# GpSimd's scale, offset and final sum in a graph kernel's node stage: groups of four row tiles instead of pairs

## The edit

GpSimd's three operations take a whole group (128x1024) at a time. Its step for a group scales it, sums the group two before, and offsets the scaled group. `A` and `C` are repeated over four row tiles instead of two. The semaphores `bn_h_ready` and `summed` count groups instead of pairs.

```diff
-        A_rows = sb("A_rows", [P, 2, D])
-        C_rows = sb("C_rows", [P, 2, D])
+        A_rows = sb("A_rows", [P, ROWS, D])
+        C_rows = sb("C_rows", [P, ROWS, D])
...
             def nodes3(group, turn, b):
-                sp.wait_ge(summed, group * 2 + 2)
+                sp.wait_ge(summed, group + 1)
...
-            def scale_rows(p):
-                pool.wait_ge(h3T_ready, p.index + 1)
-                h = hs[0:p.parts, p.slot, p.j0:p.j1, :]
-                nc.gpsimd.tensor_tensor(h, h, A_rows[0:p.parts, 0:p.rows, :], ALU.mult).then_inc(bn_scaled, 1)
...
-            def pair(p):
-                if p.shifted(1).there:
-                    scale_rows(p.shifted(1))
-                if p.shifted(-3).there:
-                    finish(p.shifted(-3))
-                if p.shifted(1).there:
-                    shift_rows(p.shifted(1))
...
+            def scale_rows(group, b):
+                pool.wait_ge(h3T_ready, group * 2 + 2)
+                n_p, n_r = size(group)
+                h = rows_of(group, hs, b)
+                nc.gpsimd.tensor_tensor(h, h, A_rows[0:n_p, 0:n_r, :], ALU.mult).then_inc(bn_scaled, 1)
+
+            def shift_rows(group, b):
+                pool.wait_ge(bn_scaled, group + 1)
...
+                nc.gpsimd.tensor_tensor(h, h, C_rows[0:n_p, 0:n_r, :], ALU.add).then_inc(bn_h_ready, 1)
+
+            def finish(group, turn, b):
+                pool.wait_ge(mixed, group * 2 + 2)
+                before(pool, out_stored[b % 2], turn * 2 + b // 2, 1, 16)
+                n_p, n_r = size(group)
+                nc.gpsimd.tensor_tensor(results[b % 2][0:n_p, 0:n_r, :], rows_of(group, hs, b), rows_of(group, xs, b),
+                                        ALU.add).then_inc(summed, 1)
+
+            def nodes3(group, turn, b):
+                scale_rows(group, b)
+                if not (isinstance(group, int) and group < 2):
+                    finish(group - 2, turn - (b < 2), (b - 2) % SLOTS)
+                shift_rows(group, b)
+            over_groups3(pool, nodes3)
+            for group in range(GROUPS - 2, GROUPS):
+                finish(group, group // SLOTS, group % SLOTS)
...
-                for j in range(2):
+                for j in range(ROWS):
                     nc.scalar.copy(A_rows[:, j, :], rows_ps[:, 0:D])
...
             def relu3(p):
                 act.wait_ge(x3_in[p.slot], p.turn * 16 + 16)
-                before(act, summed, p.index, 2 * SLOTS)
+                if p.q == 0:
+                    before(act, summed, p.group, SLOTS)
...
-                dve.wait_ge(bn_h_ready, p.index + 1)
+                dve.wait_ge(bn_h_ready, p.group + 1)
```

More of the change, by code:

```diff
@@ L497, in _, with rows_of @@
[L497 to L501, removed]
+            def rows_of(group, buffer, b):
+                n_p, n_r = size(group)
+                return buffer[0:n_p, b, 0:n_r, :]
+            def scale_rows(group, b):
[3 more added lines that the diff above has]
+                nc.gpsimd.tensor_tensor(h, h, A_rows[0:n_p, 0:n_r, :], ALU.mult).then_inc(bn_scaled, 1)
```

## What the kernel has to compute

```python
h = relu(layernorm(x))                                # per row
feat = h
hb = (h - mean0(h)) * rsqrt(var0(h) + eps) * gamma + beta   # per column: h * A + C
a_in  = segment_sum((hb @ W_in + b_in)[src] * iw, dst)
a_out = segment_sum((hb @ W_out + b_out)[dst] * ow, src)
xi = concat(a_in, a_out) @ W_x2i + b_x2i              # "pre" in the kernel
hh = hb @ W_h2h                                       # "own product"
gate = sigmoid(xi[:, :256] + hh[:, :256])
new = tanh(xi[:, 256:] + hh[:, 256:])
out = x + new + gate * (hb - new)
```

## Where the time went without the edit

| what | value |
|---|---|
| median of 3 runs | 2520.37 us (2517.18 to 2520.85) |
| the profiled execution | 2520.93 us, span 2519.2 us |
| node stage 1940 to 2519 us, busy of 579 us | TensorE 566.88, VectorE 545.21, ScalarE 387.07, GpSimd 573.02 |
| granted TensorE clock, share of DMA, node stage | 0.99, 0.77 |
| pairs from 2100 to 2400 us | 80, so 3.75 us for a pair |
| TensorE's distance from one pair's transposes to the next, at 2252 us | 3.69 us |
| start to start of one matmul of the own product, at 2253 us | 0.23 us |
| VectorE's five operations of a step, start to start without waits, at 2252 us | 3.53 us |
| one ReLU of a pair (two activations), one tanh of a pair | 1.09 us, 1.00 us |
| median from issue to landing: load of `x`, load of `pre`, store | 5.0 us, 6.9 us, 4.8 us |

### Its profile

The page is one execution under the profiler, slowest core; times in us unless marked ns, Lnnn a source line. Parts: engine busy times, 40 slices in busy tenths (PEclk is TensorE's granted clock), DMA queues, the critical chain, the costliest instruction groups (busy, mean ns, idle before and its releaser), DMA issues.

```text
span 2519.2 us, 43529 instructions
## 1 busy us (share of the span) xinstructions
PE 2202.0 (87%) x10237; PEld 1675.7 (67%) x10237; DVE 2131.4 (85%) x7509; ACT 1548.2 (61%) x3058; POOL 1804.4 (72%) x1496
## 2 busy tenths in 40 slices
PE   3555555899999999999999999999999999999998
PEld 1444343666766676667667666767788888878886
DVE  3888887888888888888888888887799999999998
ACT  1666654566666666666666666666666666666665
POOL 3111111677777777777777777776899999999999
PEclk9555555999999999999999999999999999999999
DMA  8999994577777777777777777777778787787776
GB/s 333 397 397 400 397 399 183 121 116 117 116 119 116 118 118 115 117 118 117 117 116 117 118 116 118 118 115 104 222 280 286 274 284 278 277 285 273 282 282 222
DMA packets 147618, 516.21 MB, mean 205 GB/s; under 512 B 20844, under 2 KB 21624, under 8 KB 122616
## 3 DMA queue, kind: packets, MB, share of 16 engines
q0 software_dynamic: 90336, 259.32, 49.1%
q1 hardware_dynamic: 57240, 256.43, 28.5%
HBM read 258.68 MB, written 256.98 MB: 205 GB/s over the span
## 4 chain that ended last, share of the span: by engine, by line
DVE 25%; issue 21%; ACT 21%; POOL 20%; DMA 9%; PE 2%; DVEq 1%; ACTq 1%; SPq 1%; POOLq 0%
POOL hs L476 9%; POOL hs L481 9%; ACT g L584 8%; DMA xs<-in_x 8%; DVE e_stats L803 6%; DVE out_lo L790 4%; ACT gT_hi L596 4%; DVE gT_lo L781 4%; ACT in_hi L559 4%; DVE ln_stats L722 2%; DVE e_mv L811 2%; ACT hs L512 2%; ACT s_hi L591 2%; POOL g L487 2%; DVE moved L859 1%
## 5 line engine op out<-in xcount | busy, mean ns | idle before, releaser
L458 POOL DMA_INDIRECT pre_gates<-pres,rows_u x392 | 620.1, 1582 | 210.8 <-issue 139.3
L444 POOL DMA_INDIRECT pres<-in_x,gather_cols x392 | 385.4, 983 | 168.3 <-issue 62.7
L512 ACT ACTIVATE hs<-xs,ln_b,ln_r 128x256 f32<-128x256 f32 (+1 forms) x782 | 416.1, 592 | 69.3 <-DMA xs<-in_x 69.1
L991 PE MATMUL psum<-ident,hs 128*128 128x128 f32 (+1 forms) x782 | 191.3, 426 | 186.1 <-ACT hs L512 185.9
L1023 PE MATMUL psum<-M_hi,gT_hi 128*128 128x512 f32 x784 | 326.3, 416 | 0.0
L1023 PE MATMUL psum<-Wh_hi,gT_hi 128*128 128x512 f32 (+1 forms) x782 | 310.9, 398 | 0.0
L1025 PE MATMUL psum<-M_hi,gT_lo 128*128 128x512 f32 x784 | 310.7, 396 | 0.0
L1024 PE MATMUL psum<-Wh_lo,gT_hi 128*128 128x512 f32 (+1 forms) x782 | 309.0, 395 | 0.0
L1024 PE MATMUL psum<-M_lo,gT_hi 128*128 128x512 f32 x784 | 308.8, 394 | 0.0
L1025 PE MATMUL psum<-Wh_hi,gT_lo 128*128 128x512 f32 (+1 forms) x782 | 307.7, 393 | 0.0
L991 PEld LDWEIGHTS psum<-ident,hs 128*128 128x128 f32 (+1 forms) x782 | 153.1, 223 | 224.7 <-issue 157.9
(11 more groups left out here) (148 smaller groups left out, 5376.5 us busy)
## 6 DMA issues: line engine op xcount, KB each, us to landing
pre_gates<-pres POOLq DMA_DIRECT2D x98, 1024.0 KB, 7.7
xs<-in_x SPq DMA_DIRECT2D x194, 512.0 KB, 5.0
pres<-pre_gates SPq DMA_DIRECT2D x97, 1024.0 KB, 6.9
out<-g SPq DMA_DIRECT2D x97, 512.0 KB, 4.8
pres<-in_x,gather_cols POOLq DMA_INDIRECT x392, 3.6
pre_gates<-pres,rows_u POOLq DMA_INDIRECT x392, 4.8
Wx<-in_L_gnn_W_x2i POOLq DMA_DIRECT2D x2, 512.0 KB, 8.5
xs<-in_x SPq DMA_DIRECT2D x2, 336.0 KB, 4.3
```

The lines of the kernel that those rows point to most:

```text
L444: nc.gpsimd.indirect_dma_start(out=xg[d][t % SLOTS], out_offset=None, in_=x, in_offset=bass.IndirectOffsetOnAxis(ap=gather_cols[:, t, d:d ...
L458: nc.gpsimd.indirect_dma_start(out=pre, out_offset=bass.IndirectOffsetOnAxis(ap=rows_u[:, t % SLOTS, d:d + 1], axis=0), in_=pre_new[d][t % ...
L512: ins = nc.scalar.activation(hs[0:n_p, b, j, :], xs[0:n_p, b, j, :], ACT.Relu, bias=ln_b[0:n_p, bass.ds(group, 1), j], scale=ln_r[0:n_p, b ...
L991: ins = transpose(hT_ps1[b][c][:, j * n_p:(j + 1) * n_p], hs[0:n_p, b, j, c * P:(c + 1) * P], ident[0:n_p, 0:n_p])
```

## Measured

Run time stayed within half a per cent, up by 0.41%.

The kernel became slightly slower: 2529.53 us against 2519.9 us (medians of 20 runs each), a ratio of 1.0041 with a 95% interval of 1.0029 to 1.0054. The profiled executions span 2532.6 us after and 2519.2 us before. By the starts of GpSimd's scale operations in the traces, the 13.4 us between them split as follows (before, a group's scale is that of its first pair). The node stage begins right behind the last scatters, at about 1770 us and not at 1940 us as said above; the window from 1940 us on is a part of it.

The account below looks back on a forecast made before the run. It took a three-group loop through the load of x to replace GpSimd as the pace: 7.43 to 7.57 us a group against 7.50, between -7 and +7 us, plus about 3 us filling and draining; 2522 us, range 2494 to 2548.

Parts of the forecast that it names:

- almost no change: Whole kernel: GpSimd's saving turns into waits for x; 2522 us predicted, within 0.2% given a chance of 0.24.
- GpSimd's saving: Node stage: a 1024-wide operation takes about 2.4 us, 7.15 us per group instead of 7.5, about 34 us over 97 groups.
- slower end: Load of x lands 5.0 us after issue and its scatter adds: 7.7 us per group, about 2540 us; slower: chance 0.40.
- The ceiling: Node stage: TensorE's own work of about 3.6 us a pair, VectorE's 3.53 us, limit the gain to some 25 us.
- The loop through the load: Node stage, sum through load of x to next scale: 22.3 to 22.7 us for three groups, between -7 and +7 us.
- The likeliest time: Whole kernel: 2522 us as the predicted time, within a range of 2494 to 2548 us.
- Filling and draining: Start and end of the node stage: working by whole groups adds about 3 us.

## Afterwards

### Why the prediction was right, and which of its terms were off

The main cause of the measured outcome: with the sum done for four row tiles behind a scale for four, the load of `x` starts so late that a loop over three groups (sum, load, ReLU, tanh, mixing, own product, transposes, scale) takes 22.7 us, 7.576 us a group, more than the 7.508 us at which GpSimd itself paced the kernel before. Loading `x` to a place where nothing waits for it, at the same moments and with the same traffic, brought the kernel from 2529.5 to 2519.1 us; storing each result ahead of the load, which let the ReLU start 0.50 us later, cost another 20 us. Over 93 groups the loop gives +6.3 us, and the fill of the stage, +3.6 us up to the fourth group's scale, nearly all the rest of the 9.6 us by which the kernel became slower.

The forecast of almost no change, with GpSimd's saving turned into waits for `x`, was right in its mechanism. The direction was hardly forecast: a slower end had a chance of 0.40 and a faster one of 0.36.

- **GpSimd's saving.** Forecast: 2.4 us for a 1024-wide operation and about 34 us in all if GpSimd stayed the pace. The operation took 2.41 us, so the term was right. Its saving was a little larger than the forecast 0.35 us a group: the starts lie 2.36 and 2.35 us apart where nothing waits, about 7.1 us a group. But GpSimd did not stay the pace, and waited 0.45 us for transposes in 38 of some 40 groups. By the Trainium skill, "GPSIMD Engine Reference", section "Elementwise — side-by-side cycle accounting", such an operation on two tensors runs at about 2.6 cycles an element, and the engine's clock is given in "Trainium Kernel Development and Optimization", section "NeuronCore Architecture", as 1.2 GHz: 2.17 ns an element as an estimate. The traces agree: one scale took 1296 ns before and 2409 ns after, and (2409 - 1296) ns over the 512 added elements is 2.17 ns.
- **The ceiling, mis-sized.** Forecast: TensorE needs about 3.6 us a pair, so up to 25 us could be won. It needs 3.69 us: with `x` loaded aside and the offset given out in pairs, the groups came every 7.387 us with no wait of TensorE left. Against 7.508 us before, the ceiling is 0.12 us x 93, about 11 us. The 3.69 us were in the table of before, and a sum (14 matmuls at 0.23 us and the transposes) was used in its place. A busy share would not have shown it: TensorE is busy 299.14 of the 300 us from 2100 to 2400 us before, 297.98 after, and 300.00 in the run with the sum first. The Trainium skill, "Trainium Kernel Development and Optimization", section "Performance Expectations", warns that matmul busy time is a bad measure of the distance to the roofline because matmuls are pipelined; these three numbers agree.
- **The loop through the load.** Forecast: 22.3 to 22.7 us for three groups, -7 to +7 us in all. Measured: 22.71 us in one passage, 7.576 us a group on average, +6.3 us, the upper end. The mechanism was right; that the sum met its upper end is in part luck. The load, forecast at 4.4 to 4.8 us from issue to ReLU, took 4.26 us in that passage and 4.23 us in the mean (4.25 us before the change), while three short steps were longer than forecast: VectorE's turn up to the start of the own product 3.76 us for 3.5, the next pair 3.69 us for 3.6, and transposes up to the scale 0.68 us for 0.4. The likeliest time took the middle of the range, and this is the larger part of the 7.5 us between 2522 and 2529.5 us.
- **Filling and draining.** Forecast: 3 us for working by whole groups. Measured: 3.6 us from the first scale to the fourth group's, which now waits for its group's second pair, and -0.2 us at the end: about right. The forecast left out the copying of `A` and `C` over two further tiles, 1.06 us on ScalarE; no run shows that this reached the total.
- **The slower end.** Named as the strongest way to it: a load that lands 5.0 us after issue, near 2540 us. It did not come: in the node stage the median is 4.0 us before and after; the page's 5.0 us mixes in the loads of the first stage.
- **Not seen.** The forecast named no second loop (scale, sum, offset, mixing, own product, transposes, next scale but one), though the wait of the mixing for the whole group's offset is in the diff. It sits at 7.47 us a group, so the forecast's lower end of 7.43 us could not have come with `x` on time either, and most of the gain is undone: with the load out of the way the kernel took 2519.1 us, the same as before; with the offset given out in pairs as well it took 2511.6 us.

Doing the sum ahead of the scale, with all else as in the change, made the kernel 0.22% faster than before (2513.2 us, ratio 0.9968 to 0.9988), with 7.384 us a group. It shortens both loops, since the offset too then ends earlier. So the wider operations need not cost time: the order of the three within GpSimd's step decided.

### What to carry to other kernels

When an operation is made coarser to save its fixed cost, follow what its end releases: here a load, whose landing returns to the same engine three groups later, and such a loop, divided by the number of groups it spans, is a pace like that of any engine. List these loops beside the engines' own paces, for here only the longest showed clearly in the waits, and removing it uncovered the next one (7.58 us a group with the load in the loop, 7.47 with it out, then 7.39, TensorE's own). Within a coarser step, put first the part that frees a buffer for a transfer, and take the other engines' paces from the distance of one step's start to the next, not from busy shares or products.

### What the runs showed that was not expected

Issuing the 512 KB store ahead of the 512 KB load did not slow the load: its median from issue to landing stayed at 4.0 us, and it came later only by its later issue (0.56 us on average; the ReLU behind it started 0.50 us later). The store, issued first, landed 3.0 us after issue where it took 4.8 us behind the load, with the DMA engines 73.4% busy from 2100 to 2400 us there and 77.9% in the kernel after. Of that fall, some 2 points are the slower pace alone (estimate: 77.9 x 7.576 / 7.783 is 75.8). Why the store gains and the load does not lose was not looked into.
